# Splitting each expert group's loads into a first-layer step and a second-layer step

## The diff under test

The semaphore of the loads is split: `loaded` now covers W1 and b1, `second` covers W2 and b2. Rows, W1 and b1 of the group after next are issued when this group's Gelu is done, ahead of the store; W2 and b2 are issued behind the store, as before. The up part waits for `loaded` alone, and the down part waits for `second`.

```diff
--- before.py
+++ after.py
@@ -1982,10 +1982,10 @@
             return i * 3 + v, (i * 3 + v) * GM, 2
         return i + NBIG, i * P + NBIG * GM, 1
 
-    with Mem(nc) as m, stage(nc, "loaded0", "loaded1", "turned", "kept", "up", "shaped", "down", "out0", "out1",
+    with Mem(nc) as m, stage(nc, "loaded0", "loaded1", "second0", "second1", "turned", "kept", "up", "shaped", "down", "out0", "out1",
                              "stored0", "stored1", "rows0", "rows1") as (
-            block, loaded0, loaded1, turned, kept, up, shaped, down, out0, out1, stored0, stored1, rows0, rows1):
-        loaded, out_made, stored = (loaded0, loaded1), (out0, out1), (stored0, stored1)
+            block, loaded0, loaded1, second0, second1, turned, kept, up, shaped, down, out0, out1, stored0, stored1, rows0, rows1):
+        loaded, second, out_made, stored = (loaded0, loaded1), (second0, second1), (out0, out1), (stored0, stored1)
         have_rows = (rows0, rows1)
         w1 = m.sb("x_w1", [P, 2, DC, hidden])
         w2 = m.sb("x_w2", [P, 2, fb, D])
@@ -2001,31 +2001,41 @@
 
         @block.sync
         def _(sp):
-            def load(i, v):
+            def load_first(i, v):
                 b, at, lo, many = v % 2, *where(i, v)
                 e = sp.value_load(expert[0:1, bass.ds(at, 1)], min_val=0, max_val=NX - 1)
                 sp.dma_start(xr[:, b, 0:many], rows[bass.ds(lo, many * P)].rearrange("(k p) d -> p k d", p=P)).then_inc(have_rows[b], 16)
                 sp.dma_start(w1[:, b], w1p[e].rearrange("(k p) f -> p k f", p=P)).then_inc(loaded[b], 16)
                 sp.dma_start(b1[:, b], b1p[e].rearrange("(k p) -> p k", p=P), allow_slow_non_contiguous=True).then_inc(loaded[b], 16)
-                sp.dma_start(w2[:, b], w2p[e].rearrange("(k p) f -> p k f", p=P)).then_inc(loaded[b], 16)
-                sp.dma_start(b2[:, b], b2p[e].rearrange("(a d) -> a d", a=1).broadcast_to([P, D])).then_inc(loaded[b], 16)
+
+            def load_second(i, v):
+                b, at, lo, many = v % 2, *where(i, v)
+                e = sp.value_load(expert[0:1, bass.ds(at, 1)], min_val=0, max_val=NX - 1)
+                sp.dma_start(w2[:, b], w2p[e].rearrange("(k p) f -> p k f", p=P)).then_inc(second[b], 16)
+                sp.dma_start(b2[:, b], b2p[e].rearrange("(a d) -> a d", a=1).broadcast_to([P, D])).then_inc(second[b], 16)
 
             def save(i, v):
                 b, at, lo, many = v % 2, *where(i, v)
                 sp.wait_ge(out_made[b], i * 2 + v // 2 + 1 + b)
                 sp.dma_start(out_rows[bass.ds(lo, many * P)].rearrange("(k p) d -> p k d", p=P), y[:, b, 0:many]).then_inc(stored[b], 16)
 
+            def turn_over(i, v):
+                sp.wait_ge(shaped, (i * 4 + v + 1) * fb + CREDIT)
+                load_first(i + v // 2, (v + 2) % 4)
+                save(i, v)
+                load_second(i + v // 2, (v + 2) % 4)
+
             for b in range(2):
                 sp.sem_inc(stored[b], 16)
-                load(0, b)
+                load_first(0, b)
+                load_second(0, b)
             with sp.Fori(0, NS - 1) as i:
                 for v in range(4):
-                    save(i, v)
-                    load(i + v // 2, (v + 2) % 4)
-            for v in range(4):
+                    turn_over(i, v)
+            for v in range(2):
+                turn_over(NS - 1, v)
+            for v in range(2, 4):
                 save(NS - 1, v)
-                if v < 2:
-                    load(NS - 1, v + 2)
             for b in range(2):
                 sp.wait_ge(stored[b], 16 * (2 * NS + 1))
 
@@ -2043,7 +2053,7 @@
             def body(i, more):
                 for v in range(4):
                     b, g, width = v % 2, i * 4 + v, gt[v] * P
-                    pe.wait_ge(loaded[b], (i * 2 + v // 2 + 1) * 64)
+                    pe.wait_ge(loaded[b], (i * 2 + v // 2 + 1) * 32)
                     pe.wait_ge(kept, g + 2)
                     for f in range(fb):
 
@@ -2058,6 +2068,7 @@
                     elif more:
                         turn_rows(i + 1, 0)
                     pe.wait_ge(shaped, (g + 1) * fb + CREDIT)
+                    pe.wait_ge(second[b], (i * 2 + v // 2 + 1) * 32)
                     for j in range(gt[v]):
                         pe.wait_ge(out_made[1 - b], i * 2 + v // 2 + 1)
                         for f in range(fb):
```

## The program it belongs to

```python
xn = _layernorm(x)                                   # N, D = 3125, 256; F = 1024, E = 8, K = 2
shared = gelu(xn @ W1s + b1s) @ W2s + b2s
topw, topi = jax.lax.top_k(softmax(xn @ Wr), K)
topw = topw / jnp.sum(topw, axis=-1, keepdims=True)
mask = jnp.sum(one_hot(topi, E) * topw[..., None], axis=-2)
h = gelu(jnp.einsum('bsd,edf->bsef', xn, W1p) + b1p)
priv = jnp.einsum('bsef,efd->bsed', h, W2p) + b2p
x = x + shared + jnp.einsum('bsed,bse->bsd', priv, mask)
```

## Where the time went without the edit

| What | before |
|---|---|
| median of 3 runs | 3122.19 us (3118.53 to 3122.58) |
| the profiled execution: its own time, span | 3122.14 us, 3120.3 us |
| PE busy | 2395.7 us (77%) |
| PEld, DVE, ACT, POOL busy | 1772.1, 1412.4, 1073.2, 1379.2 us |
| mean granted TensorE clock | 0.873 of full speed |
| up matmuls, L2052: first and last start | 1164.3 us, 1621.7 us |
| DMA: moved, mean | 367.75 MB, 118 GB/s |

### Profiler output for the unedited kernel

How to read it: one execution, slowest core, us unless ns; L and a number is a source line. 1 busy time by engine, 2 the same in 40 slices (tenths; PEclk the granted TensorE clock), 3 DMA queues, 4 the chain that set the end, 5 groups by cost and what they waited for, 6 DMA issues and landing times. The chain is left out here.

```text
span 3120.3 us, 43655 instructions
## 1 busy us (share of the span) xinstructions
PE 2395.7 (77%) x11888; PEld 1772.1 (57%) x11888; DVE 1412.4 (45%) x3386; ACT 1073.2 (34%) x2815; POOL 1379.2 (44%) x1390
## 2 busy tenths in 40 slices
PE   3899456767669989989975788776655987775996
PEld 3465234444447768877864454554454765664675
DVE  6655356666674300000006212223577655555767
ACT  2422234444432112222223544335202554442320
POOL 1122477777710230000005777777351777775300
PEclk8999777787879899999997899888855999997998
DMA  5256444444410035565553433333293333334101
GB/s 181 97 167 202 136 111 116 117 113 115 112 44 1 31 118 168 178 202 169 181 165 119 136 106 105 105 106 105 74 327 108 100 100 102 103 103 117 30 1 41
DMA packets 239199, 367.75 MB, mean 118 GB/s; under 512 B 65470, under 2 KB 169482, under 8 KB 238989
## 3 DMA queue, kind: packets, MB, share of 16 engines
q0 software_dynamic: 63360, 178.37, 19.8%
q1 hardware_dynamic: 145152, 155.24, 15.9%
q10 hardware_dynamic: 30476, 31.66, 3.0%
HBM read 305.64 MB, written 59.52 MB: 117 GB/s over the span
## 5 line engine op out<-in xcount | busy, mean ns | idle before, releaser
L1135 POOL DMA_INDIRECT ag_rows<-rows,e_bsrc x392 | 393.9, 1005 | 244.3 <-SPq L1146 110.6
L1353 POOL DMA_INDIRECT at_rows<-values,e_brow x392 | 391.6, 999 | 139.8 <-issue 92.9
L2608 POOL DMA_INDIRECT cm_rows<-rows,e_bsrc x392 | 372.1, 949 | 140.3 <-issue 92.9
L1429 PE MATMUL at_part<-at_msg,x 128*128 128x265 f32 x880 | 280.2, 464 | 83.3 <-DVE at_msg L1584 47.7
L2688 PE MATMUL cm_part<-cm_rows,cm_one 128*128 x880 | 257.2, 429 | 107.7 <-SPq L2615 88.3
L1160 PE MATMUL banks<-ag_msg,ag_one 128*128 128x258 f32 x880 | 245.9, 416 | 96.5 <-DVE ag_msg L1192 52.2
L2688 PEld LDWEIGHTS cm_part<-cm_rows,cm_one 128*128 128x128 f32 x880 | 167.9, 207 | 190.3 <-issue 171.8
L2129 POOL DMA_INDIRECT je_y<-expert_out,slots x50 | 48.8, 976 | 513.8 <-issue 512.5
L1429 PEld LDWEIGHTS at_part<-at_msg,x 128*128 128x128 f32 x880 | 184.9, 226 | 155.0 <-DVE at_msg L1584 76.5
L1160 PEld LDWEIGHTS banks<-ag_msg,ag_one 128*128 128x128 f32 x880 | 170.9, 204 | 155.5 <-issue 67.6
L2810 DVE TENSOR_TENSOR h<-h,cm_part 128x256 f32 x220 | 92.3, 419 | 360.7 <-PE cm_part L2688 331.2
(11 more groups left out here) (635 smaller groups left out, 4122.4 us busy)
## 6 DMA issues: line engine op xcount, KB each, us to landing
x_w<-in_L_ffn_W1p SPq DMA_DIRECT2D x32, 1024.0 KB
x_w<-in_L_ffn_W2p SPq DMA_DIRECT2D x32, 1024.0 KB
values<-p_hv ACTq DMA_DIRECT2D x25, 1088.0 KB, 4.9
p_brow<-local_row SPq DMA_DIRECT2D x44, 320.0 KB, 3.8
xn_acc<-local_row SPq DMA_DIRECT2D x44, 320.0 KB
xn_acc<-low_row SPq DMA_DIRECT2D x49, 256.0 KB, 4.6
expert_in<-z_z POOLq DMA_DIRECT2D x7, 1024.0 KB
at_rows<-values,e_brow POOLq DMA_INDIRECT x392, 2.8
```

What stands on the lines that cost most here:

```text
L1135: pool.indirect_dma_start(rows[:, b % slots, k, :], None, table, bass.IndirectOffsetOnAxis(index[:, k, b:b + 1], 0)).then_inc(gathered[b % ...
L1353: pool.indirect_dma_start(rows[:, b % RING, k, :], None, table, bass.IndirectOffsetOnAxis(e.block_row[:, k, b:b + 1], 0)).then_inc(gathere ...
L1429: last = pe.matmul(part[:, n % deep, 0:wide], one[:, n // U % 2, k, n % U, :], msg[:, n % 4, k, :], start=(k == 0), stop=(k == K2 - 1))
L2608: pool.indirect_dma_start(rows[:, b % SLOTS, k, :], None, table, bass.IndirectOffsetOnAxis(e.block_src[:, k, b:b + 1], 0)).then_inc(gather ...
```

## Timing with the edit

Faster: a run takes 1.6% less time than it did.

| What | before | changed |
|---|---|---|
| median | 3122.39 us (3118.53 to 3128.39, 4 runs) | 3071.69 us (3070.55 to 3073.68, 4 runs) |
| span of the profiled execution | 3120.3 us | 3070.3 us |
| first row load issued, last down matmul begun | 1153.28 us, 1625.8 us | 1150.32 us, 1575.2 us |
| between the two | 472.5 us | 424.9 us |

The changed kernel is faster: the ratio to the kernel before is 0.9837, with a 95% interval of 0.982 to 0.9854. The expert stage is 47.6 us shorter. Behind it 1494.5 us became 1495.1 us. The stage also began 3.0 us sooner, though nothing ahead of it was changed; six profiles of kernels with the same code there put that moment between 1150.3 and 1158.8 us, so this is scatter and no gain of the change.

The account below looks back on a forecast made before the run. TensorE was taken to set the expert stage's pace, stopping only for late loads. Savings of 24.9 + 7.5 + 11 + 3 = 46 us, all on the path to the barrier, gave 3076 us, range 3065 to 3092 us.

Parts of the forecast that it names:

- The main cause: Expert stage, once in each of eight rounds: the load issued just before the 128-row group, over in about 8 us, lands late.
- The sum: Expert stage, path to the barrier: 24.9 + 7.5 + 11 + 3 = 46 us saved.
- seven waits for weights: Between rounds, TensorE's waits for the whole set of weights should go: 31.7 - 6.8 = 24.9 us.
- seven waits for rows: Between rounds, TensorE's waits for rows should go: 12.6 - 5.1 = 7.5 us.
- slow up parts behind the pauses: Up parts after the seven pauses return up to 7 x 1.79 = 12.5 us, of which 11 were counted.
- the first group's start: The stage's first group starts without W2, saving an estimated 3 us of its 6.8 us wait.
- Both parts together exceed the lateness: Between rounds: starting rows and W1 7.17 us earlier, and up parts not awaiting W2 and b2, together exceed 4.3 us of lateness.
- W2 leave no sooner than before: Loads of the expert stage: W2 is issued when it was before and is wanted a whole up part later.
- the 7.17 us of the forecast: Loads of the expert stage: rows and W1 start earlier by the down part, 7.17 us.
- The feared rival: Down part waits for W2, interleaved with W1, some 7 us a round instead of 4.3: about 3141 us; chance of slower 0.02.

## Looking back

### Why the prediction was right, and where it was off

**The main cause.** One load in four was late: the one for the group behind the 128-row group. That group is over in about 8 us, so TensorE waited on average 1.1 us for rows and 3.6 us for weights in each of seven rounds, and then ran the next up part in 9.0 us in place of 7.1 us. The change removed this pause and the slow up part behind it. With both of its parts undone for that load alone, and kept for the other three of each round, the kernel took 3126.24 us beside 3121.61 us of the kernel before. With the early issue of rows, W1 and b1 at that load alone, and every up part waiting for W2 and b2 as before, it took 3077.65 us beside 3121.88 us.

**The sum.** It was forecast as 46 us, and the stage became 47.6 us shorter:

| Term | forecast | measured |
|---|---|---|
| seven waits for weights | 24.9 us | 24.9 us, all gone |
| seven waits for rows | 7.5 us | 7.5 us, all gone |
| slow up parts behind the pauses | 11 us | 13.6 us |
| the first group's start | 3 us | 0.9 us |

The measured terms make 46.9 us of the 47.6 us. That the sum came so close is in part luck: the slow up parts were 2.6 us more than forecast and the first group 2.1 us less, and the two misses nearly cancel. The up matmuls were busy 214.7 us before and 202.0 us after; since the first group's became 0.9 us slower, the other seven gave 12.7 + 0.9 = 13.6 us. The other 3 us of the 50 us between the two profiled spans lie ahead of the stage, in code that did not change, and are scatter.

**The slow up parts, 11 us forecast.** This term was too small. The forecast took the 1.79 us of one round seven times and then cut the 12.5 us to 11. Over the seven rounds the up part took 9.0 us on average, 1.94 us more than without a pause, and in one of them 10.15 us. Behind each of the seven pauses stands a stretch of 3 us with a granted clock of 0.50 to 0.55 (the first is 1222 to 1225 us, 0.50); the changed kernel has 1.00 from 1170 to 1570 us. The Trainium skill, "TensorE: Matmul & The Clock Gate", section "What's actually happening", says that the throttled state is the default and that activity releases it. The trace agrees: the clock was 0.50 to 0.55 behind the pauses, and 1.00 over those 400 us, in which TensorE was busy for 98.8% of the time.

**The first group, 3 us forecast.** This term was too large: 0.9 us. The group was to start without waiting for W2. Its up part before, then in the changed kernel:

```profile
1164.31 8.56 PE L2052 MATMUL x_up<-x_xt,x_w 128*128 128x256 f32 x32 [6.80 <-DMA x_b<-in_L_ffn_b2p]
```

```profile
1159.50 9.49 PE L2062 MATMUL x_up<-x_xt,x_w 128*128 128x256 f32 x32 [5.22 <-DMA x_b<-in_L_ffn_b1p]
```

The up part did start sooner, 9.18 us after the first row load was issued in place of 11.03 us, but that is 1.85 us and not 3. W2 was issued 1.8 us behind W1, and W1 and b1 were complete only 8.3 us after W1's issue; that W2 held them up is likely but not shown apart. Then its up part took 9.49 us in place of 8.56 us, and the clock stayed at 0.50 for longer (1160 to 1164 us at 0.50 after the change; before, the first 4 us of that up part had 0.60). Down to the first down matmul 0.9 us was left. In the run with the finer wait alone (the up part waits only for W1 and b1, but all loads are issued behind the store again), whose first group is loaded in the same order, it was 1.3 us, so the term has some scatter.

**Both parts together exceed the lateness.** This held, and by more than was said: each part alone nearly suffices. From the issue of the third group's store to the up part behind the 128-row group, in one round of each kernel (for the two single parts the round with the longest wait for weights; with the finer wait alone the other six had none, with the early issue alone the others had 0.4 us or less):

| Kernel | us | TensorE waited |
|---|---|---|
| before | 1514.48 - 1503.05 = 11.4 | 1.06 + 3.19 us |
| the finer wait alone, 3082.41 us | 1218.05 - 1209.19 = 8.9 | 1.24 + 0.43 us |
| the early issue alone (the up part still waits for W2 and b2), 3081.01 us | 1226.00 - 1218.15 = 7.9 | 0.59 us |
| both, 3071.69 us | 1472.04 - 1464.94 = 7.1 | none |

TensorE needs about 7.1 us for what lies between, so the load was 4.3 us late in this round. The finer wait takes 2.6 us off; behind the pause that is left the up part took 7.17 us, at a granted clock of 1.00. The early issue takes 3.6 us off even though the up part still waits for W2. Here the forecast was off: it had W2 leave no sooner than before. With rows and W1 already on their way, W2 was issued 1.2 us after the store in place of 2.9 us, and landed 5.3 us after its issue (median). With the finer wait alone, where all loads are issued behind the store, it took 7.1 us. The rows left 6.9 us ahead of the store in place of 1.3 us behind it, which is 8.2 us earlier and not the 7.17 us of the forecast.

**The feared rival.** The forecast feared that W1 of one group and W2 of another would be interleaved, so that the down part would wait for W2. The DMA engines are indeed busy nearly without a break behind the 128-row group that starts at 1464.29 us in the changed kernel (93% from 1466 to 1480 us), but no down part of the stage waits for a load. There W2 is issued at 1466.09 us, is there about 5.2 us later (the median), and is wanted at 1479.67 us. That is about 8.4 us of room.

### What to carry to other kernels

Look at a double buffer by its shortest step: the late load is the one issued at the start of a short group, and an average over the groups hides it. Count what follows a pause too: here 32.4 us of waits brought 13.6 us of slow matmuls with them. When two remedies act on the same pause, their gains don't add (the stage became 39.3 us and 41.8 us shorter with one alone, 47.6 us with both), so try each alone before both are kept.

### What the runs showed of the hardware

A load of 1 MB lands later when another was issued just ahead of it on the same queue. W2 landed 7.1 us after its issue (median) with W1 issued 1.7 us ahead of it, in the kernel with the finer wait alone, and 5.2 us after it in the changed kernel, where W1 is issued about 7.5 us ahead. The Trainium skill, "DMA: Bandwidth & Descriptors", section "Two DMAs through the same engine are not ordered", says that the descriptors within one queue of one DMA engine start in order but are pipelined. The runs show the overlap, but not the order of the starts: with the finer wait alone, W1 and b1 were complete at 1218.05 us, and W2, issued at 1212.73 us, landed an estimated 1.8 us later (by its median of 7.1 us), less than the 5.2 us that it took with W1 long ahead.

Behind a pause of 1.05 us and 3.34 us, with 4.1 us of matmuls between, the clock was 0.50; behind one of 1.24 us and 0.43 us it stayed at 1.00. It can fall when the pause is already over: for the up part that begins at 1514.48 us in the kernel before, the clock was still 1.00 in the half us ahead of it, and 0.50 from 1515.5 to 1518 us.

Issuing a load can itself take time: the b2 load kept the sync engine for 3.12 us when it was the fifth in a row (at 1506.70 us, before), and for 0.44 us behind a W2 that was issued 7.5 us after its W1 (at 1466.65 us, changed). What held it up is not shown.
